# Gates and positions of a causal attention applied chunk by chunk beside attention, and its denominators inverted once per chunk

**Trace summary.** How to read it: one execution, slowest core, us unless ns; L and a number is a source line. 1 busy time by engine, 2 the same in 40 slices (tenths; PEclk the granted TensorE clock), 3 DMA queues, 4 the chain that set the end, 5 groups by cost and what they waited for, 6 DMA issues and landing times. The chain is left out here.

```text
span 2640.6 us, 37611 instructions
## 1 busy us (share of the span) xinstructions
PE 2055.0 (78%) x11670; PEld 1097.2 (42%) x11671; DVE 1144.9 (43%) x2172; ACT 1505.1 (57%) x1919; POOL 765.7 (29%) x574
## 2 busy tenths in 40 slices
PE   5666200079999999999999976777674999999980
PEld 2434100023332233222222224455443888888870
DVE  5888677655322222112111102344434555555553
ACT  3555311159999999999999961221221444444430
POOL 2444266410000000000000002232322677777764
PEclk9888655559999999999999988888886999999995
DMA  3111155534333322222222221010101333232314
GB/s 69 64 64 56 40 169 170 174 84 102 87 82 72 76 70 69 70 63 74 66 62 63 68 69 47 32 40 32 56 16 42 92 93 92 91 93 90 95 61 126
DMA packets 122577, 203.09 MB, mean 77 GB/s; under 512 B 22385, under 2 KB 46193, under 8 KB 122482
## 3 DMA queue, kind: packets, MB, share of 16 engines
q1 hardware_dynamic: 111730, 180.83, 24.8%
q10 hardware_dynamic: 8448, 12.58, 1.3%
q0 software_dynamic: 2304, 8.39, 0.9%
HBM read 147.23 MB, written 46.14 MB: 73 GB/s over the span
## 5 line engine op out<-in xcount | busy, mean ns | idle before, releaser
L893 ACT ACTIVATE ex<-ps_s 128x1024 f32<-128x1024 f32 (+3 forms) x1152 | 984.5, 1133 | 64.7 <-DVE ps_s L956 51.3
L926 PE MATMUL ps_o<-ex,vx 128*32 128x512 f32 (+3 forms) x4608 | 582.7, 578 | 0.4 <-ACT ex L893 0.4
L909 PE MATMUL ps_s<-qs,ks 48*128 48x512 f32 (+3 forms) x2304 | 502.4, 480 | 62.2 <-DMA ks<-rows_scratch 39.9
L909 PEld LDWEIGHTS ps_s<-qs,ks 48*128 48x128 f32 x2304 | 215.4, 187 | 627.0 <-ACT ex L893 454.0
L956 DVE TENSOR_TENSOR ps_s<-ps_s,causal 128x256 f32<-128x256 f32 x256 | 102.5, 430 | 732.5 <-PE ps_s L909 732.5
L1148 POOL DMA_DIRECT2D xc<-in_x x1 | 0.9, 948 | 1033.2 <-POOLq L794 1033.2
L1697 DVE SCALAR_TENSOR_TENSOR y<-ps_yy,comb,y 128x256 f32 x480 | 199.1, 477 | 153.0 <-issue 149.4
L1629 POOL TENSOR_TENSOR wl<-raw,wh 128x768 fp32r<-128x768 f32 x122 | 226.2, 1854 | 24.0 <-ACT wh L1604 23.9
L1635 POOL TENSOR_TENSOR hlo<-hh,hhi 128x512 fp32r<-128x512 f32 x120 | 155.9, 1300 | 143.8 <-ACT hhi L1615 143.8
L1611 ACT ACTIVATE sg<-ps_g 128x512 f32<-128x512 f32 x120 | 71.9, 599 | 185.3 <-PE ps_u L1649 185.3
L663 PE MATMUL ps_ct<-ident,stage 128*128 128x128 f32 x64 | 17.8, 434 | 176.8 <-POOL stage L626 176.8
(11 more groups left out here) (196 smaller groups left out, 3087.4 us busy)
## 6 DMA issues: line engine op xcount, KB each, us to landing
ks<-rows_scratch SPq DMA_DIRECT2D x288, 192.0 KB, 3.4
raw<-in_experts_w SPq DMA_DIRECT2D x122, 384.0 KB, 3.0
rows_scratch<-high SPq DMA_DIRECT2D x64, 256.0 KB
qs<-rows_scratch SPq DMA_DIRECT2D x64, 192.0 KB, 4.3
qkt_scratch<-qkt ACTq DMA_DIRECT2D x8, 1024.0 KB, 4.2
qk_in<-qkt_scratch SPq DMA_DIRECT2D x16, 512.0 KB, 4.0
rows_scratch<-low SPq DMA_DIRECT2D x32, 256.0 KB
xin<-in_x SPq DMA_DIRECT2D x8, 512.0 KB, 4.6
```

The lines of the kernel that those rows point to most:

```text
L893: s.activation(ex[step % ERING][:, 2 * p:2 * p + 2, off:], ps_s[u % SRING][:, :, off:], ACT.Exp, scale=DH ** -0.5 / QSCALE).then_inc(s_ex, 1)
L909: ins = t_.matmul(ps_s[u % SRING][:, i, off:], ks[s % KRING][lo:lo + SROWS, p, j * P:(j + 1) * P], qs[n % 2][lo:lo + SROWS, p, off:], star ...
L926: ins = t_.matmul(ps_o[n % 2][h * VW:(h + 1) * VW, off:], vx[:, kb, head, :], ex[step % ERING][:, h, off:], start=opens(step), stop=closes ...
```

**Old kernel.**

- time, median of 3 (lowest to highest): 2644.16 us (2643.33 to 2644.59)
- profiled execution's own time: 2642.24 us
- its span: 2640.6 us
- TensorE matmul busy: 2055.0 us (78%)
- VectorE busy: 1144.9 us (43%)
- ScalarE busy: 1505.1 us (57%)
- GpSimd busy: 765.7 us (29%)
- mean DMA rate: 77 GB/s

**Computes.**

```python
q, k = _rope(_l2norm(xn @ Wq)), _rope(_l2norm(xn @ Wk))
clock = softplus(xn @ clock_w + clock_b)               # one per token and head
gcp = exp(clip(cumsum(-softplus(xn @ gate_w + gate_b), axis=1), -60, 50))
p = xn @ p_w + p_b
p_exp = exp(p - max(p, axis=1)) * clock                # maximum over all tokens
p_cs = cumsum(p_exp, axis=1)
q = q * gcp / (p_cs + 1e-8)
k = k / (gcp + 1e-8) * p_exp
out = softmax(causal(q @ k.T / sqrt(16))) @ v
```

**Change tried.**

`stack_phase` is gone. The projection stage also computes the clocks ahead of the other projections, applies their softplus together with that of the gates, and stores positions, gates and clocks (repeated 16 times) to HBM; the values go straight into their place beside the ones, which GpSimd fills; the maximum of the positions is taken per chunk. In attention, before its first group, the two units of chunk 0 are worked through one after the other; the two units of chunk c + 1 are worked in pieces behind the diagonals of the groups of chunk c. GpSimd now does both halves of the split (it did neither before), with one buffer for each part. VectorE copies a group's sums and denominators out undivided; the denominators of a chunk go to HBM, come back on 128 partitions, are inverted, go out again and are spread over 16 partitions a head by 16 transfers, and VectorE multiplies the chunk of results. The rings of key tiles and of exponentials are one buffer shorter. The diff, cut to its core (`sums`, `divisors`, `inverse` and `scale` do what the pieces of the same names in `stack_phase` did; `load_unit` and `store_unit` issue 4 loads and 6 stores):

```diff
+                act.wait_ge(s_softclk, c)
+                for use in range(2):
+                    act.wait_ge(s_w, USES * c + use + 1)
+                    lo = KT * CH + use * 2 * H
+                    s.activation(gx[:, lo:lo + 2 * H], ps_w[:, use, 0:2 * H], ACT.Copy).then_inc(s_wr, 1)
+                act.wait_ge(s_pmax, c)
+                act.wait_ge(s_ptout, 16 * c)
                 for m in range(KT):
-                    act.wait_ge(s_w, USES * c + m + 1)
-                    s.activation(keep["pt"][:, m, bass.ds(c * CH, CH)], ps_w[:, m % 2, :], ACT.Identity,
+                    use = 2 + m
+                    act.wait_ge(s_w, USES * c + use + 1)
+                    s.activation(px[:, m, :], ps_w[:, use % 2, :], ACT.Identity,
                                  bias=gpb[:, KT + m:KT + m + 1]).then_inc(s_wr, 1)
...
+                for use in range(2):
+                    out = bank(c, use)
+                    for t in range(2):
+                        tok = slice((2 * use + t) * P, (2 * use + t + 1) * P)
+                        for k in range(KT):
+                            ins = m_.matmul(out[:, t * H:(t + 1) * H], xnt[:, k, tok], wc[:, k, :], start=(k == 0),
+                                            stop=(k == KT - 1))
+                    ins.then_inc(s_w, 1)
...
-    SRING, KRING, ERING, LAG = 3, 5, 4, 2
+    SRING, KRING, ERING, LAG = 3, 4, 3, 2
...
+                    sp.dma_start(a["den"][c, g * GH + h:g * GH + h + 1, :],
+                                 out[n % 2][h * VW + DH:h * VW + DH + 1, :]).then_inc(s_att[n % 2], 16)
...
+            def spread_denominators(c):
+                sp.wait_ge(s_rden, c + 1)
+                sp.dma_start(a["rden"][c].rearrange("h (b n) -> (h b) n", b=BLOCKS), den[:, :]).then_inc(s_rdenout, 16)
+                sp.wait_ge(s_rdenout, 16 * (c + 1))
+                if c:
+                    sp.wait_ge(s_norm, c)
+                for h in range(H):
+                    lo = h % (H // KT) * DH
+                    sp.dma_start(rdenb[lo:lo + DH, h // (H // KT), :],
+                                 a["rden"][c, h:h + 1, :].to_broadcast([DH, CH])).then_inc(s_rdenb, 16)
+            for m in range(KT):
+                load_unit(0, m)
+            sp.dma_start(causal[:, :], a["causal"]).then_inc(s_const, 16)
+            for m in range(KT):
+                store_unit(0, m)
+            load_unit(1, 0)
+            for n, (c, g) in enumerate(GROUPS):
+                if g % 2 == 0:
+                    sp.wait_ge(s_rows[g // 2], 16 * STORES * (c + 1))
+                if n >= 2:
+                    sp.wait_ge(s_st, PAIRS * (ends[n - 2] + 1))
+                load(qs[n % 2], 0, g, c, s_q[n % 2])
+                for s, (of, k) in enumerate(SLOTS):
+                    if of == n:
+                        if s >= KRING:
+                            sp.wait_ge(s_st, PAIRS * TPC * (s - KRING + 1))
+                        load(ks[s % KRING], 1, g, k, s_k[s % KRING])
+                if n >= 2:
+                    store_sums(n - 2)
+                if g == 0:
+                    if c:
+                        store_unit(c, 1)
+                    if c + 1 < NCH:
+                        load_unit(c + 1, 1)
+                if g == 1 and c:
+                    load_denominators(c - 1)
+                if g == 2:
+                    if c:
+                        spread_denominators(c - 1)
+                    if c + 1 < NCH:
+                        store_unit(c + 1, 0)
+                    if c + 2 < NCH:
+                        load_unit(c + 2, 0)
             for n in range(len(GROUPS) - 2, len(GROUPS)):
-                store(n)
-            for i in range(2):
-                sp.wait_ge(s_att[i], 16 * GH * len(GROUPS) // 2)
+                store_sums(n)
+            load_denominators(NCH - 1)
+            spread_denominators(NCH - 1)
...
+            def numerator(c, m):
+                u = KT * c + m
+                pool.wait_ge(s_div, u + 1)
+                g_.tensor_tensor(gt[m][:, :], gt[m][:, :], ge8[m][:, :], ALU.mult).then_inc(s_num, 1)
+            def factors(c, m):
+                u = KT * c + m
+                pool.wait_ge(s_rec, u + 1)
+                pool.wait_ge(s_num, u + 1)
+                pool.wait_ge(s_full, u)
+                g_.tensor_tensor(fac[:, 0, :], gt[m][:, :], rec[m][:, :], ALU.mult).then_inc(s_rge, 1)
+                pool.wait_ge(s_rge, 2 * u + 1)
+                g_.tensor_tensor(rec[m][:, :], rec[m][:, :], pcs8[m][:, :], ALU.mult).then_inc(s_rge, 1)
+                pool.wait_ge(s_rge, 2 * u + 2)
+                g_.tensor_tensor(fac[:, 1, :], rec[m][:, :], pexp[m][:, :], ALU.mult).then_inc(s_fac, 1)
+            def parts(c, m):
+                u = KT * c + m
+                pool.wait_ge(s_full, u + 1)
+                if u:
+                    before = u - 1
+                    pool.wait_ge(s_rows[before % KT], 16 * STORES * (before // KT + 1))
+                g_.tensor_copy(high[:, :, :], full[:, :, :]).then_inc(s_high, 1)
+                pool.wait_ge(s_high, u + 1)
+                g_.tensor_tensor(low[:, :, :], full[:, :, :], high[:, :, :].bitcast(F32), ALU.subtract).then_inc(s_low, 1)
+            for m in range(KT):
+                numerator(0, m)
+                factors(0, m)
+                parts(0, m)
+            for c, g in GROUPS:
+                if c + 1 < NCH:
+                    if g == 0:
+                        numerator(c + 1, 0)
+                        factors(c + 1, 0)
+                    if g == 1:
+                        parts(c + 1, 0)
+                        numerator(c + 1, 1)
+                    if g == 2:
+                        factors(c + 1, 1)
+                    if g == 3:
+                        parts(c + 1, 1)
...
+                if on_diagonal(step) and j == TPC - 1 and g < KT and c + 1 < NCH:
+                    positions(c + 1, g)
...
+            def take_sums(n):
                 dve.wait_ge(s_pv, ends[n] + 1)
                 if n >= 2:
+                    dve.wait_ge(s_att[n % 2], 32 * GH * (n // 2))
+                v.tensor_copy(out[n % 2][:, :], ps_o[n % 2][:, :]).then_inc(s_out, 1)
+            def denominators(c):
+                dve.wait_ge(s_den, 16 * (c + 1))
+                v.reciprocal(den[:, :], den[:, :]).then_inc(s_rden, 1)
+            def normalise(c):
+                dve.wait_ge(s_rdenb, 16 * H * (c + 1))
+                chunk = att[:, :, c * CH:(c + 1) * CH]
+                v.tensor_tensor(chunk, chunk, rdenb[:, :, :], ALU.mult).then_inc(s_norm, 1)
+            for m in range(KT):
+                sums(0, m)
+                divisors(0, m)
+                inverse(0, m)
+                scale(0, m)
+            dve.wait_ge(s_const, 16)
             for step in range(len(STEPS)):
                 if on_diagonal(step):
+                    mask(step)
                 n, s, j = STEPS[step]
+                c, g = GROUPS[n]
+                if on_diagonal(step) and j == TPC - 1:
+                    if n:
+                        take_sums(n - 1)
+                    if c + 1 < NCH:
+                        if g == 0:
+                            sums(c + 1, 0)
+                            divisors(c + 1, 0)
+                            inverse(c + 1, 0)
+                        if g == 1:
+                            scale(c + 1, 0)
+                            sums(c + 1, 1)
+                            divisors(c + 1, 1)
+                        if g == 2:
+                            inverse(c + 1, 1)
+                        if g == 3:
+                            scale(c + 1, 1)
+                    if c and g == 2:
+                        denominators(c - 1)
+                    if c and g == 3:
+                        normalise(c - 1)
+            take_sums(len(GROUPS) - 1)
+            denominators(NCH - 1)
+            normalise(NCH - 1)
```

More of the change, by code:

```diff
@@ L70, in project_phase @@
     LN_STEPS = 2
-    DVE_STEPS = 2 * LN_STEPS + 8 + KT
-    USES = 2 * KT + TPC
+    DVE_STEPS = 2 * LN_STEPS + 7 + KT
+    USES = 2 + 2 * KT + TPC
+    GW = KT * CH + TPC * H
+    BACK = TPC + 1
     with ExitStack() as ctx:
@@ L83, in project_phase @@
         wqk = sb("wqk", [P, KT, 2 * D])
-        wvc = sb("wvc", [P, KT, D + H])
+        wv = sb("wv", [P, KT, D])
+        wc = sb("wc", [P, KT, H])
+        clockb = sb("clockb", [P, H])
         wgp = sb("wgp", [P, KT, 2 * D])
@@ L105, in project_phase @@
         qkt = sb("qkt", [P, 2 * KT, CH])
[L106 to L109, removed]
+        gx = sb("gx", [P, GW])
+        ga = sb("ga", [P, GW])
+        gl = sb("gl", [P, GW])
+        gd = sb("gd", [P, GW])
         gsum = sb("gsum", [P, KT, CH])
+        gex = sb("gex", [P, KT, CH])
+        px = sb("px", [P, KT, CH])
+        clkt = sb("clkt", [H, CH])
+        ones_col = sb("ones_col", [P, H])
         spare = sb("spare", [P, 1])
@@ L148, in project_phase @@
         s_gexp = sem("p1_gexp")
-        NLOADS = 12
+        s_gtout = sem("p1_gtout")
```

(190 more changed lines are left out.)

322 lines of the change are left out of this document (45 added, 277 removed).

**Outcome.** New time over old: 1.0069, so slower.

The changed kernel takes 2662.59 us (median of 4 runs, 2659.41 to 2665.45) against 2644.38 us before. The ratio is 1.0069, with a 95% interval of 1.0052 to 1.0086: slower by 0.7%. The profiled execution took 2663.23 us, its span is 2661.6 us.

A forecast was written before the change was run, and what follows sets the result against it. Attention was taken as bound by ScalarE, the stretch before it as VectorE handing units to GpSimd and back. Terms: 2644 - 183 + 10 + 13 + 5 + 50 = 2539 us, stated as 2542, range 2500 to 2590.

The forecast's parts named there:

- What is removed: Stretch before attention: all but two of sixteen units leave it, about 50 of 233 us stay, 183 us less.
- The projections gain pieces on every engine: First stage, before attention: added pieces on every engine cost 5 us more.
- The first three chunks of attention: Attention: groups too short to hide the unit on VectorE and added transfers before the next group's loads, 50 us more.
- everything hidden from the fourth on: Attention from the fourth chunk on: unit work on VectorE and added transfers both hidden, no time added.
- ScalarE's position exponentials: Attention: fourteen position exponentials of 0.71 us now sit between ScalarE's others, 10 us more.
- The end of attention: Last chunk's denominators go out, come back, are inverted and spread by 16 transfers, about 13 us more.
- The strongest way to the other side: Attention: issuing queue, some 50 more transfers per chunk, delays loads 25 us in all eight chunks, 2664 us; slower given 0.03.

**Why the prediction was wrong.**

The forecast was 2542 us, range 2500 to 2590, faster with a chance of 0.95; measured were 2662.6 us, slower by 0.7%. The main cause is two places where an engine or a queue now waits ahead of work that does not need the result. In the projections, ScalarE's copies of clocks and positions into single buffers wait for VectorE and hold the banks that TensorE needs next: with two buffers for both, the kernel took 2621.6 us, 41.0 us less. In attention, the queue that issues all loads waits for the inverted denominators and issues 16 transfers ahead of the next group's queries and keys: with these behind the loads, it took 2588.0 us, 74.6 us less. With both undone it took 2546.8 us, 3.7% faster than before.

That the forecast comes within 5 us of this last kernel is in part luck. Compared with the forecast's terms, that kernel's projections cost 19 us more and its stretch ahead of attention saved 13 us less, while attention lost 19 us less and its end 2 us less.

- **What is removed, forecast at 183 us: nearly right.** The stretch between projections and attention fell from 229.1 to 58.1 us, by 171.0 us. Two units in a row, with their loads and stores, were put at 50 us.
- **The projections gain pieces on every engine, forecast at 5 us: the step that failed most.** The stage grew by 66.9 us: six chunks went from 33.1 to 40.1 us each, 12.5 us came in the first chunk and as much behind the seventh. The forecast named only added pieces and no added wait. A copy to a single buffer may not start before the reader of the last chunk is through, and in a stage where VectorE, ScalarE and TensorE hand a chunk round, that shifts everything behind it. With two buffers for both, so without the two waits, 24.3 us of the 66.9 were left (328.0 against 303.7 us). With two buffers for the positions alone the kernel moved by -4.8 us, with two for the gates' and clocks' input alone by +7.9 us: each wait stands ready behind the other.
- **The first three chunks of attention, forecast at 50 us, and everything hidden from the fourth on: right in kind, too small.** The 50 us were taken and not worked out from rows. Attention grew by 113.9 us where 60 were forecast, with ten for ScalarE's position exponentials. The forecast named the added transfers that stand ahead of the next group's loads, but not that the queue itself would wait ahead of them, 12.9, 13.8 and 6.5 us in chunks 1 to 3 (counted from 0), for an inversion that VectorE does in the group before. The gaps of 27.9, 21.6, 12.7, 6.5 and 4.7 us reach to the sixth chunk, and in the fifth and sixth without a wait of the queue for the inversion. With the 16 transfers behind the loads, ScalarE's idle time for masks within attention is still 70.0 us, against 30.8 us before (51.3 less the first one's 20.5). Of it 59.5 us lie in the first two chunks, and both reasons that the forecast named show there: 14.5 us (gaps of 7.4 and 7.1) end behind a unit's pieces on VectorE, and 29.8 us (12.7, 10.2 and 6.9) with keys that were loaded behind a unit's stores and loads.
- **The end of attention, forecast at 13 us: right, 10.6 us.** The copies, the round trip and the 16 transfers take 19.9 us where the division took 9.3 us.
- **The strongest way to the other side, the queue holding back the loads in all eight chunks by 25 us each, "which gives 2664 us": the right place, and the right total by chance.** The 2664 does not follow from the forecast's own terms: 200 us in place of the 50 give 2689. The queue does hold back the next group's loads, but in five chunks and not in eight, by 73.4 us in gaps and not by 200; the rest of the loss came from the projections, which that sentence did not consider.

**What to carry to other kernels.**

When work is moved beside another stage, go through every wait that it brings and ask what stands behind it in program order on that engine or queue; a queue that waits for a result should first issue every load that does not need it. A buffer that was large enough for the whole tensor and becomes one chunk long may need a second copy if its writer stands in a loop with its reader. Where two waits stand behind each other, take away both before either is acquitted: here each alone moved the time by less than 8 us, both together by 41 us.

**What was not expected of the hardware.**

A fill on GpSimd seems to have held up VectorE. In the changed kernel's first chunk GpSimd fills the ones beside the values while VectorE scales four tiles; in the second chunk there is no fill:

```profile
15.50 6.95 POOL L360 MEMSET vx<- 128x4096 f32 x2
15.58 7.99 DVE L237 TENSOR_SCALAR xn<-x,mv,rstd 128x256 f32<-128x256 f32 x4 [1.40 <-POOL rstd L338]
...
54.98 1.38 DVE L237 TENSOR_SCALAR xn<-x,mv,rstd 128x256 f32<-128x256 f32 x4 [1.40 <-POOL rstd L338]
```

The four scalings take 7.99 instead of 1.38 us, the first of them 7.02 us: it ends at 22.60 us, 0.15 us behind the end of the fills at 22.45 us. TensorE's first products wait for these scalings, so up to 6.6 us of the 12.5 us that the first chunk grew by can come from this. The same shows ahead of attention, where one scaling beside GpSimd's subtraction takes 2.31 us and ends 0.3 us behind it, where it takes 0.42 us alone:

```profile
380.99 0.42 DVE L916 TENSOR_SCALAR pcs<-pcs 128x512 f32<-128x512 f32 x1
...
392.72 3.13 POOL L795 TENSOR_TENSOR low<-full,high 128x1024 fp32r<-128x1024 f32 x1
...
393.82 2.31 DVE L916 TENSOR_SCALAR pcs<-pcs 128x512 f32<-128x512 f32 x1
```

The Trainium skill, "SBUF — State Buffer", section "Who interferes with whom", says that VectorE in its two-port modes, which a `tensor_scalar` can enter, and GpSimd share one pair of ports, and that whichever comes first keeps it for its whole instruction while the other is blocked. The trace agrees: both scalings started after GpSimd's instruction and ended 0.15 and 0.3 us behind its end; beside the two fills, which follow each other, VectorE came through only after the second. No run here moved the fills elsewhere, so the cause is read from these times and not shown by a run.
